# Both attentions of the merged stage: one 64-row strip a head, queries turned by eight heads, and another owner for part of the expert weight split

**Trace summary.** The page is one execution under the profiler, slowest core; times in us unless marked ns, Lnnn a source line. Parts: engine busy times, 40 slices in busy tenths (PEclk is TensorE's granted clock), DMA queues, the critical chain, the costliest instruction groups (busy, mean ns, idle before and its releaser), DMA issues. The chain is left out here.

```text
span 395.9 us, 7545 instructions; the slowest of 8 cores (385.5 to 395.9 us)
## 1 busy us (share of the span) xinstructions
PE 345.3 (87%) x2850; PEld 282.2 (71%) x2850; DVE 221.2 (56%) x486; ACT 186.8 (47%) x426; POOL 147.3 (37%) x84
## 2 busy tenths in 40 slices
PE   0989876893999999999996489999989986999996
PEld 0544654652898889888884258887768576999996
DVE  3487765537734656436423376754545366677743
ACT  2476652222574656657451735553535143454430
POOL 2000141100767768776730277422000056444400
PEclk9999998565799999999999569988978896888887
DMA  5598500960159999999990345400000054150000
GB/s 140 153 325 281 194 2 20 258 207 1 37 192 269 272 290 336 308 306 303 297 277 9 109 148 172 141 20 2 2 0 2 0 161 128 33 161 2 1 2 23
DMA packets 37035, 55.24 MB, mean 140 GB/s; under 512 B 2666, under 2 KB 27656, under 8 KB 36872
## 3 DMA queue, kind: packets, MB, share of 16 engines
q1 hardware_dynamic: 36472, 54.53, 46.0%
q10 hardware_dynamic: 528, 0.24, 0.3%
HBM read 53.38 MB, written 0.23 MB: 135 GB/s over the span
## 5 line engine op out<-in xcount | busy, mean ns | idle before, releaser
L776 POOL TENSOR_TENSOR w_first<-w_staged,w_first 128x1024 f16<-128x1024 f32 x32 | 69.7, 2200 | 54.9 <-ACT w_first L767 54.9
L1354 POOL TENSOR_TENSOR m_split<-w_staged,m_split 128x1024 f16<-128x1024 f32 x24 | 51.1, 2136 | 45.5 <-ACT m_split L1347 29.6
L1284 PE MATMUL ex_yb<-w_second,ex_h 128*128 128x256 f32 x256 | 59.2, 384 | 0.2 <-DVE ex_yf L1175 0.2
L1284 PEld LDWEIGHTS ex_yb<-w_second,ex_h 128*128 128x128 f32 x256 | 47.4, 190 | 6.2 <-issue 0.5
L1272 PE MATMUL ex_hid<-ex_xT,w_first 128*128 128x128 f16 x768 | 47.8, 225 | 0.9 <-ACT ex_xT L1216 0.8
L1272 PEld LDWEIGHTS ex_hid<-ex_xT,w_first 128*128 128x128 f16 x768 | 45.2, 101 | 3.6 <-issue 3.4
L1229 ACT ACTIVATE ex_h<-ex_hid,b 128x128 f32<-128x128 f32 x128 | 36.5, 368 | 18.0 <-PE ex_hid L1272 18.0
L1180 DVE SCALAR_TENSOR_TENSOR ex_y<-ex_yf,ex_slot_gate,ex_y 128x256 f16<-128x256 f32 x16 | 28.9, 1807 | 9.3 <-ACT ex_y L1243 9.3
L2089 PE MATMUL ex_z<-hT,m_split 128*128 128x224 f16 x192 | 27.6, 289 | 3.7 <-DVE ex_p L2011 3.6
L1175 DVE TENSOR_TENSOR ex_yf<-ex_yb,b 128x256 f32<-128x256 f32 x16 | 6.8, 425 | 40.5 <-PE ex_yb L1284 40.5
L2089 PE MATMUL ex_u<-hT,m_split 128*128 128x224 f16 x192 | 27.1, 285 | 1.2 <-PEq L107 1.2
(11 more groups left out here) (334 smaller groups left out, 621.0 us busy)
## 6 DMA issues: line engine op xcount, KB each, us to landing
w_staged<-in_w SPq DMA_DIRECT2D x16, 1024.0 KB, 15.2
w_second<-in_w SPq DMA_DIRECT2D x16, 1024.0 KB, 13.3
w_staged<-in_m_w SPq DMA_DIRECT2D x24, 512.0 KB, 5.8
b<-in_b SPq DMA_DIRECT2D x1, 2048.0 KB, 12.4
xa_wl<-in_w0l SPq DMA_DIRECT2D x1, 768.0 KB, 12.9
k<-khi SPq DMA_DIRECT2D x16, 46.9 KB, 7.0
ctx<-in_ctx SPq DMA_DIRECT2D x2, 281.2 KB
rows<-in_rows SPq DMA_DIRECT2D x1, 544.5 KB, 17.5
```

What stands on the lines that cost most here:

```text
L776: eng.tensor_tensor(core.w_first[:, e % RING, 1, at], core.w_staged[:, e % STAGES, at], core.w_first[:, e % RING, 0, at], ALU.subtract).th ...
L1284: last = pe.matmul(yb[0:SLOTS, 0:D], h[:, e % 2, f, :], core.w_second[:, e % RING, f * D:(f + 1) * D], start=(f == 0), stop=(f == FC - 1))
L1354: eng.tensor_tensor(core.m_split[e][:, 1, n, :], core.m_staged[:, e % M_STAGED, n, :], core.m_split[e][:, 0, n, :], ALU.subtract).then_inc ...
```

**Old kernel.**

| what | value |
|---|---|
| time, median of 3 | 400.71 us |
| the profiled execution's own time; its span on the slowest core | 397.8 us; 395.9 us |
| TensorE busy (matmul) / weight load | 345.3 us (87%) / 282.2 us (71%) |
| VectorE / ScalarE / GpSimd busy | 221.2 / 186.8 / 147.3 us |
| "at", cross-attention steady part, 231.0 to 274.6 us | TensorE busy 41.83 of 43.60 us, granted clock 0.92 |
| "at", self-attention part, 274.6 to 307.4 us | TensorE busy 30.04 of 32.80 us, clock 0.84 |
| "ex1", 317.6 to 396.0 us | TensorE busy 71.24 of 78.40 us, clock 0.79 |

**Computes.**

```python
x = x + tanh(g_xattn[0]) * L0_xattn(ctx, layernorm(x), mask, ...)   # resampler attention
x = x + tanh(g_ffn[0])   * L0_ffn(layernorm(x), ...)                # 16 experts chosen by Sinkhorn routing
x = x + tanh(g_xattn[1]) * L1_xattn(layernorm(x), ctx, ctx, ...)    # the first attention of the merged stage
x = x + tanh(g_ffn[1])   * L1_ffn(layernorm(x), ...)                # self-attention, then 8 experts, top 2
# L1_xattn: 16 heads of 16, 112 queries (S), 375 keys (C), no mask
attn = softmax(einsum('bhqd,bhkd->bhqk', q, k) * SCALE); out = einsum('bhqk,bhkd->bhqd', attn, v) @ Wo + bo
# L1_ffn:
h = x + attention(rmsnorm(x), wq, wk, wv, wo, freqs_cis)            # causal, rotary, 16 heads of 16
out = h + moe_ffn(rmsnorm(h), router_w, w1, w2, w3)                 # silu(x w1) * (x w3) @ w2, 8 experts, 512 wide
```

**Patch.** The four score terms of one head now stand in 64 rows (49 used): two heads to 128 rows, one array q in place of q1 and q2, one k in place of k1 and k2. One transpose turns two heads, so four turn eight. The scores of a group with 125 keys are four matmuls of 112 columns over 49 rows; the maxima are still one matmul a head, now over 48 rows. A group takes four heads of the same strip. GpSimd's fill of k covers 6000 columns where that of k2 covered 3000. The three pieces of the fifth expert are split in "at" (highs on ScalarE, lows on GpSimd); the low halves of the last three experts (nine pieces) go from GpSimd to VectorE in "ex1"; the top-2 search writes to an array of its own (l3), so the wait for the exponentials comes later. The order list is rewritten for turns of eight heads, and one dummy matmul is gone.

```diff
-M_PIECES = {"at": range(0, 3 * 4), "ex1": range(3 * 4, 3 * E1)}
+M_PIECES = {"at": range(0, 3 * 5), "ex1": range(3 * 5, 3 * E1)}
+M_LOW_BY = ["pool" if j in M_PIECES["at"] else "dve" for j in range(3 * E1)]
...
-DIAGONAL = 128 + PAD
+STRIP = 128 // 2
+TERMS = 3 * HD1
...
-    core.q1, core.q2 = (keep(n, [S, B, H1 // HG, HG * DIAGONAL], F16) for n in ("q1", "q2"))
+    core.q = keep("q", [S, B, H1 // 2, 2 * STRIP], F16)
...
-        core.k1, core.k2 = (keep(n, [128, B, H1 // HG, C], F16) for n in ("k1", "k2"))
+        core.k = keep("k", [128, B, H1 // 2, C], F16)
...
-        first, second = slice(i * PAD, i * PAD + HD1), slice(i * PAD + HD1, (i + 1) * PAD)
-        for odd in range(2):
-            of = slice((HG * odd + i) * HD1, (HG * odd + i + 1) * HD1)
-            for to, at, half in ((self.core.k1, first, self.khi), (self.core.k1, second, self.klo), (self.core.k2, first, self.khi)):
-                sp.dma_start(to[at, :, odd:H1 // HG:2, :], half[of, :, :, :]).then_inc(self.core.k_moved, 16)
+        for h in (2 * i, 2 * i + 1):
+            of, pairs = slice(h * HD1, (h + 1) * HD1), slice(h // 2, H1 // 2, H1 // 2 // DC)
+            for n, half in enumerate((self.khi, self.klo, self.khi)):
+                first = h % 2 * STRIP + n * HD1
+                sp.dma_start(self.core.k[first:first + HD1, :, pairs, :], half[of, :, :, :]).then_inc(self.core.k_moved, 16)
...
-                pool.memset(core.k2[:], 1.0).then_inc(prep.k2_filled, 1)
+                pool.memset(core.k[:], 1.0).then_inc(prep.k_filled, 1)
...
-                    if j in ARRAYS_AFTER:
-                        pool.memset((core.q1, core.q2)[ARRAYS_AFTER.index(j) // B][:, ARRAYS_AFTER.index(j) % B, :, :], 0.0)
+                    if j == QUERIES_AFTER:
+                        pool.memset(core.q[:], 0.0)
...
+def wait_low(core, eng, n):
+
+    for by in ("pool", "dve"):
+        after(eng, core.m_low[by], M_LOW_BY[:n].count(by))
...
-    order = [("cx", 0, 0), ("cx", 1, 0), ("cq", 0, 0), ("cq1T", 0, 0)] + of(0, "cmax", HG, 0) + of(0, "cmax", HG, 1)
-    order += [("cq1T", 0, 1)] + of(0, "cmax", HG, 2) + of(0, "cmax", HG, 3) + of(1, "cmax", HG, 0) + [("cq2T", 0, 0)]
-    order += of(1, "cmax", HG, 1) + [("cq1T", 0, 2)] + of(1, "cmax", HG, 2) + of(1, "cmax", HG, 3)
...
+    order = [("cx", 0, 0), ("cx", 1, 0), ("cq", 0, 0), ("cq1T", 0, 0)]
+    order += [e for i in range(HG) for e in of(0, "cmax", HG, i)] + of(1, "cmax", HG, 0) + of(1, "cmax", HG, 1) + [("cq1T", 0, 1)]
+    order += of(1, "cmax", HG, 2) + of(1, "cmax", HG, 3) + of(2, "cmax", HG, 0) + [("cq2T", 0, 0)] + of(2, "cmax", HG, 1)
...
+    order += [("sst", 0, 0), ("sxr", 1, 0), ("smax", 0, 3), ("sst", 0, 1), ("sx", 1, 0), ("sq2T", 0, 1), ("spv", 0, 0), ("sst", 0, 2),
+              ("sqk", 1, 0), ("spv", 0, 1), ("sst", 0, 3), ("sturn", 1, 0), ("spv", 0, 2), ("spv", 0, 3), ("shalf", 1, 0),
+              ("sout", 0, 0), ("sq1T", 1, 0), ("skT", 1, 0), ("shT", 0, 0), ("smax", 1, 0), ("smax", 1, 1), ("skT", 1, 1),
+              ("sq1T", 1, 1), ("sv", 1, 0), ("sq2T", 1, 0), ("smax", 1, 2), ("sst", 1, 0), ("smax", 1, 3), ("sst", 1, 1),
+              ("swo", 0, 0), ("swo", 0, 1), ("sq2T", 1, 1), ("spv", 1, 0), ("sst", 1, 2), ("spv", 1, 1), ("sst", 1, 3),
+              ("shn", 0, 0), ("spv", 1, 2), ("spv", 1, 3), ("srouter", 0, 0), ("sout", 1, 0), ("shT", 1, 0), ("swo", 1, 0),
+              ("swo", 1, 1), ("shn", 1, 0), ("srouter", 1, 0)]
...
-                 ("cst", 1, 5): 1, ("cst", 1, 8): 1}
+                 ("cst", 1, 5): 1, ("cst", 1, 8): 1, ("cst", 1, 11): 1, ("sst", 0, 1): 1, ("sst", 0, 3): 1}
 M_LOWS_AFTER = {("cq1T", 0, 0): 4, ("cst", 0, 2): 2, ("cst", 0, 5): 1, ("cst", 0, 8): 1, ("cst", 0, 11): 1, ("cst", 1, 2): 1,
-                ("sxr", 0, 0): 1, ("shalf", 0, 0): 1}
-STEADY_AFTER = {("spv", 1, 3): 3, ("shT", 1, 0): 2, ("swo", 1, 1): 9, ("shn", 1, 0): 3, ("srouter", 1, 0): 6}
+                ("sxr", 0, 0): 1, ("shalf", 0, 0): 1, ("shalf", 1, 0): 3}
+STEADY_AFTER = {("spv", 1, 3): 3, ("shT", 1, 0): 2, ("swo", 1, 1): 8, ("shn", 1, 0): 3, ("srouter", 1, 0): 6}
 
...
+        def of_head(h, rows):
+
+            return slice(h % 2 * STRIP, h % 2 * STRIP + rows)
+
+        def query(qT, n, h, rows):
+
+            return qT[of_head(h, rows), n % 2, h // 2 % NC * S:(h // 2 % NC + 1) * S]
+
+        def head(c, i):
+
+            return H1 // 2 * (c // 2) + 2 * i + c % 2
...
-                        act.activation(k_places(b, 0)[:, :, 0:HD1], qk[:, b, 1, :, :], ACT.Copy).then_inc(khi_ready, 1)
-                        act.activation(diagonal(q1, b).rearrange("p h (two d) -> p h two d", two=2),
-                                       widen(qk[:, b, 0, :, :], 2, 2), ACT.Copy).then_inc(sq1_ready, 1)
-                        act.activation(k_places(b, 1)[:, :, 0:HD1], qk[:, b, 1, :, :], ACT.Copy).then_inc(sk2_ready, 1)
+                        act.activation(places(kk, b)[:, :, 0:TERMS].rearrange("p h (z d) -> p h z d", z=3)[:, :, 0:3:2, :],
+                                       widen(qk[:, b, 1, :, :], 2, 2), ACT.Copy).then_inc(khi_ready, 1)
+                        act.wait_ge(q2T_written, at("cq2T", b, 1))
+                        act.activation(first_two(q, b), widen(qk[:, b, 0, :, :], 2, 2), ACT.Copy).then_inc(sq1_ready, 1)
...
-                            pe.wait_ge(m_ready, at("cmax", b, j * HG + HG - 1))
-                        for i in range(HG):
-                            last = pe.transpose(bank[:].bitcast(F16)[:, i * S:(i + 1) * S],
-                                                own_block((q1, q2)[what == "cq2T"], b, j, i), idh)
+                            pe.wait_ge(m_ready, at("cmax", b, 2 * HG * (j + 1) - 1))
+                        for i in range(NC):
+                            last = pe.transpose(bank[:].bitcast(F16)[:, i * S:(i + 1) * S], q[:, b, NC * j + i, :], idh)
                         last.then_inc((q1T_written, q2T_written)[what == "cq2T"], 1)
                     if what == "cmax":
-                        c, i = j // HG, j % HG
-                        pe.wait_ge(q1T_ready, at("cq1T", b, c))
-                        pe.matmul(bank[0:S, 0:C], q1T[:, at("cq1T", b, c) % 4, i * S:(i + 1) * S], k1[:, b, c, :],
+                        n, h = at("cq1T", b, j // HG // 2), head(j // HG, j % HG)
+                        pe.wait_ge(q1T_ready, n)
+                        pe.matmul(bank[0:S, 0:C], query(q1T, n, h, TERMS), k[of_head(h, TERMS), b, h // 2, :],
                                   start=True, stop=True).then_inc(max_written, 1)
                     if what == "cst":
                         c, t = j // CT, j % CT
-                        keys = slice(t * CP, (t + 1) * CP)
-                        pe.wait_ge(q2T_ready, at("cq2T", b, c))
-                        pe.matmul(bank[0:CP, 0:W], k1[:, b, c, keys], q1T[:, at("cq1T", b, c) % 4, :], start=True, stop=False)
-                        pe.matmul(bank[0:CP, 0:W], k2[:, b, c, keys], q2T[:, at("cq2T", b, c) % 4, :], start=False, stop=True)\
-                          .then_inc(st_written, 1)
+                        n = at("cq2T", b, c // 2)
+                        pe.wait_ge(q2T_ready, n)
+                        for i in range(HG):
+                            h = head(c, i)
+                            last = pe.matmul(bank[0:CP, i * S:(i + 1) * S], k[of_head(h, TERMS + 1), b, h // 2, t * CP:(t + 1) * CP],
+                                             query(q2T, n, h, TERMS + 1), start=True, stop=True)
+                        last.then_inc(st_written, 1)
                     if what == "cpv":
                         g, i = NC * b + j // HG, j % HG
                         pe.wait_ge(probs_ready, CT * (g + 1))
-                        o = bank[0:S, j % (H1 // 2) * VW:(j % (H1 // 2) + 1) * VW]
+                        h = head(j // HG, i)
+                        o = bank[0:S, h % (H1 // 2) * VW:(h % (H1 // 2) + 1) * VW]
...
-                            last = pe.matmul(bank[0:S, i * S:(i + 1) * S], q1T[:, n % 4, i * S:(i + 1) * S], kT[:, b, 0, j, :],
+                            h = head(j, i)
+                            last = pe.matmul(bank[0:S, i * S:(i + 1) * S], query(q1T, n, h, TERMS), kT[of_head(h, TERMS), b, h // 2, :],
                                              start=False, stop=(i == HG - 1))
                         last.then_inc(smax_written, 1)
                     if what == "sst":
                         n = at("sst", b, j)
                         pe.matmul(bank[0:S, 0:W], causal_heads[:, 0:S], ident_scaled[:], start=True, stop=False)
-                        pe.matmul(bank[0:S, 0:W], kT[:, b, 0, j, :], q1T[:, n % 4, :], start=False, stop=False)
-                        pe.wait_ge(kT_ready, at("skT", b, 1))
-                        pe.wait_ge(sq2T_ready, n)
-                        pe.matmul(bank[0:S, 0:W], kT[:, b, 1, j, :], q2T[:, n % 4, :], start=False, stop=True)\
-                          .then_inc(sst_written, 1)
```

(98 more changed lines are left out.)

71 lines of the change are left out of this document (31 added, 40 removed).

**Estimate beforehand.** TensorE was taken to bound the merged attention stage. From 400.7 us, minus 6.0 (net attention), minus 4.5 (last experts), plus 2.6 (longer fill), it summed to 392.6 us; predicted 392.5 us, between 386 and 398.5 us.

**Effect.** The edit cost 9.2% of the run time.

The changed kernel takes 435.98 us (median of four, 433.36 to 445.69) against 399.71 us for the kernel before in the same comparison: ratio 1.092, 95% interval 1.060 to 1.124. It is slower by about 36 us, where 8 us less was forecast (392.5 against 400.71). The profiled execution took 438.19 us, its slowest core 436.4 us.

The account below looks back on a forecast made before the run.

Parts of the forecast that it names:

- the first one: Merged attention stage: TensorE's work is nearly all on the path; removed work, counted at full clock, is 9.0 us.
- The saved work: Both attentions, TensorE: 3.2 us from transposes, 4.3 us from cross-attention scores, 1.5 us from self-attention matmuls; 9.0 us less.
- the later start of the scores: Merged stage: first scores wait for eight heads' maxima instead of four, giving back about 1 us.
- 2 us given back: Self-attention: three more ScalarE weight copies between a softmax and the turned queries' copy, partly lower clock after idling; about 2 us.
- The last experts: Last experts: low halves moved to VectorE end TensorE's idling and half-clock output matmuls; 5.3 us, counted as 4.5 us.
- The longer fill: Ahead of routing: GpSimd's key array fill doubles from 2.60 to about 5.2 us, VectorE's normalizations behind it; +2.6 us.
- The rival: Attention: TensorE idles for VectorE's maxima, clock falls to 1.2 GHz over much of 70 us; about 405 us; slower chance 0.08.

Follow-up runs that it names:

- the weight part alone: Kernel before with only the fifth expert split in the merged stage, last three experts' low halves on VectorE, top-2 search in its own array: 402.40 us beside 404.10 us.

**Why the prediction was wrong.**

It foresaw 392.5 us (386 to 398.5) and gave slower by over 1% a chance of 0.08. Measured: 435.98 us, ratio 1.092.

**The main cause.** The step that failed is the first one: it counted the removed work by durations at full clock and took it that what was left would run at full clock too. The score matmuls now read 48 or 49 rows of the array in place of 128, with half of the columns, and TensorE's clock was granted at 1.2 GHz (0.50) for all of cross-attention on seven of eight cores, where the kernel before had 0.84 on average. That stage grew from 54.0 to 82.8 us. With the kernel before left as it was and its score and maximum matmuls cut from 128 to 65 rows, the same stage took 83.1 us at 0.50 on five cores and 76.5 to 80.0 us (0.57 to 0.52) on three: fewer rows alone bring the clock down, without the new layout, order or columns. Columns count as well: the changed kernel with 128 rows had 0.60 and 67.6 us, and with each score matmul issued twice 0.78 and 60.3 us, that is, more work in less time. "TensorE busy" is no guide to this: 78.33 of 82.80 us were busy at half clock, 49.91 of 54.00 us before. The Trainium skill, TensorE: Matmul & The Clock Gate, "What's actually happening", says that a monitor sets the clock by how busy TensorE has been of late, with half rate as the default. The two levels agree (0.50 and 1.00 in the rows); in these runs the clock changed with the rows and columns of the score and maximum matmuls, and not with the engine's busy share in the profile.

**A second cost that the prediction lacks.** A matmul over 48 rows and one over 125 do not follow each other freely. A maximum matmul between two runs of six small ones made a round of 1.72 us over 48 rows, and 1.34 us over 65 and over 128 rows at the same clock. With two changes a round that is 0.19 us a change. With 65 rows for every head in the changed kernel cross-attention took 74.4 us (48 changes gone, 8.4 us) and self-attention 45.1 us in place of 57.3 us (32 changes gone, and the clock 0.73 instead of 0.60). The Trainium skill, TensorEngine Tiling (Array Packing), "Key Properties", says that changing the tiling mode drains the engine; the trace agrees in that a change has a price, the 0.19 us.

**The saved work was real, and small beside the loss.** Foreseen: 9.0 us of TensorE work less, 5.9 of them in cross-attention, less 1 us for the later start of the scores. With 65 rows both the old and the new cross-attention run at about half clock and without changes of mode: 83.1 and 74.4 us. So the change saves 8.7 us at 1.2 GHz, some 4.4 us at 2.4 GHz by estimate, near the 4.9 us foreseen. In terms of these runs cross-attention is 54.0 + 29.1 (rows) - 8.7 (work) + 8.4 (changes) = 82.8 us. The terms are differences of runs, so that they add up is no proof; the changes have one of their own, as 48 x 0.19 = 9.1 us.

**Self-attention.** Foreseen: 1.6 + 1.5 us less work and 2 us given back. With 65 or 128 rows, so without the mode changes, it took 45.1 us (43.6 to 46.9 over the cores of both runs) against 42.9 us (42.0 to 42.9), so more than all of the gain was given back. Part of that is the wait for the copy of the turned queries behind a weight copy on ScalarE, which the prediction named. It took 0.94 us in the changed kernel:

```profile
318.54 1.05 ACT L1349 ACTIVATE m_split<-w_staged 128x1024 f16<-128x1024 f32 x1
319.96 0.55 ACT L1776 ACTIVATE at_q2T<-at_mix 128x448 f16<-128x448 f16 x1
320.57 0.62 PE L1917 MATMUL at_score<-at_q2T,at_kT 49*112 49x112 f16 x4 [0.94 <-ACT at_q2T L1776]
```

In the change as it stands the mode changes and the low clock bring self-attention to 57.3 us.

**The last experts: right in kind, too careful in size.** GpSimd's low halves had held up VectorE's small products and TensorE behind them; foreseen 5.3 us, counted as 4.5. Measured: 78.2 to 71.7 us, and 71.8 us with this part alone on the kernel before. On the cores at the higher clock it was 67.7 to 68.9 us before and 61.2 to 61.4 us after, so the gain doesn't hang on the core. With VectorE's nine pieces of about 1.2 us TensorE had no wait for VectorE in this stage.

**The longer fill: right.** GpSimd's fill of the key array went from 2.60 to 5.10 us, with the normalizations behind it, foreseen as +2.6 us.

**The rival had the right level and the wrong reason.** The prediction's way to a slower time let the clock fall to 1.2 GHz through idling for VectorE's row maxima and put the kernel at 405 us. TensorE waited only 1.6 us for the maxima after and was busy 78.33 of 82.80 us. The low clock over cross-attention alone was worth 29 us, as the 65-row cut of the kernel before shows, which put that kernel at 428.3 us.

**Two small slips.** The prediction's sum, 400.7 - 6.0 - 4.5 + 2.6, comes to 392.8 us and not to the 392.6 that it gives. The 24 output matmuls that it puts at 4.84 us take 4.87 us in the trace before (332.42 to 337.29). Neither bears on the outcome.

**Left open.** How the loss in self-attention divides between changes of mode and fewer columns was not separated, nor why it kept its clock (0.86) when the kernel before read 65 rows. Two 448-column dummies ahead of each score group of the changed kernel left the clock at 0.52 and made cross-attention 98.8 us; that the changes of mode help to hold the clock down there is not excluded. With rows and columns back, the new order still took 60.3 us against 54.0 us, for a reason that no run shows.

**What to carry to other kernels.**

Before a matmul is made narrower, in rows or in columns, look at the clock row of its stage and at what wide matmuls remain: a zero-padded 128-row matmul that looks like waste can be what keeps 2.4 GHz, and at 1.2 GHz the other matmuls of the stage slow down with it (here 54.0 us became 83.1 us). If a part does go down to 48 or 49 rows, put such matmuls side by side and count the changes to full ones; at 65 rows a change had no price. Split a change of several parts and read it by stage: here one part was worth 6 us and could have been had alone.

**What the runs showed of the hardware that was not expected.**

- The granted clock was 0.50 for 83 us in a stage in which TensorE was busy 97% of the time (80.81 of 83.10 us), through reading 65 rows in place of 128 (five cores; 0.52 to 0.57 on the other three).
- Going between 48-row and 125-row matmuls cost 0.19 us a change at 1.2 GHz; between 65-row and 125-row ones nothing beyond the 128-row time.
- In the last experts some cores ran at 0.82 and others at 1.00 in one execution, with 71.8 and 61.2 us for the same instructions: with the weight part alone, the first two cores of each die at 1.00 and the other two at 0.82. The Trainium skill, TensorE: Matmul & The Clock Gate, "Seeing it yourself", states a peak-current limit of 13/16 that takes a whole die; the level agrees, but here a die held both clocks at once.
- GpSimd's fill of 6000 columns held up two VectorE normalizations (5.67 us for work of about 0.8 us). The Trainium skill, GPSIMD Engine Reference, "Specifications", says that the two engines share their SBUF interfaces; the trace agrees.
